# A two-layer graph network: one unrolled pipeline for the second layer's projection, weights folded into the context, gather indices converted once

## The edit

`project` becomes straight-line code for 25 tiles with rings of a few buffers, stores each tile on its own, and drops the second copy of the transposed rows and the copy of the normalised rows; GpSimd's two additions go, ScalarE scales the residual instead, `x * (1 + rstd) - mean * rstd`, and the output bias is added by VectorE in `attend`. In `attend`, key features are multiplied with the 128 value columns of their own half and a column of ones, not with all 257; the context is multiplied once by the output weights, so that a round applies one product where it applied two after the denominator's; the reciprocal is taken in two halves. The first round that applies the context stands outside the loop. In both edge stages one activation converts all gather indices into the unused fourth column of `sorted_edges`, and the gathers are straight-line code that waits for TensorE itself. Declarations are left out below, and so are longer removed stretches of `project`, which the kernel above shows.

```diff
-                with g.Fori(0, ROUNDS) as r:
-                    for s in range(EB):
-                        if s % QT == 0:
-
-                            g.wait_ge(staged[s // QT], r + 1)
-                            g.sem_inc(begun, 1)
-                        g.indirect_dma_start(
-                            out=rows[:, s, :], out_offset=None, in_=k.xn_d,
-                            in_offset=bass.IndirectOffsetOnAxis(ap=idx[:, s // QT, s % QT:s % QT + 1], axis=0))\
-                            .then_inc(landed[s], 16)
+                g.wait_ge(indexed, 1)
+                for t in range(ET):
+                    s = t % EB
+                    if t >= EB and s % QT == 0:
+                        g.wait_ge(summed, 1 + t - EB + QT)
+                    g.indirect_dma_start(
+                        out=rows[:, s, :], out_offset=None, in_=k.xn_d,
+                        in_offset=bass.IndirectOffsetOnAxis(ap=k.edges[:, t, 3:4].bitcast(I32), axis=0))\
+                        .then_inc(landed[s], 16)
 
             @block.scalar
             def _(sc):
-                def stage(tile, quarter):
-                    sc.activation(idx[:, quarter, :], k.edges[:, bass.ds(tile, QT), 0], ACT.Copy)\
-                        .then_inc(staged[quarter], 1)
-
-                for quarter in range(3):
-                    stage(quarter * QT, quarter)
+                sc.activation(k.edges[:, 0:ET, 3].bitcast(I32), k.edges[:, 0:ET, 0], ACT.Copy).then_inc(indexed, 1)
...
-                        if s == 2:
-                            sc.wait_ge(summed, 1 + r * EB)
-                            stage(r * EB + 3 * QT, 3)
-                        if s in (6, 10, 14):
-                            quarter = s // QT - 1
-                            sc.wait_ge(summed, 1 + r * EB + (quarter + 1) * QT)
-                            stage(r * EB + EB + quarter * QT, quarter)
...
-                g.memset(vv[:, :, D:D + 1], 1.0).then_inc(blank, 1)
+                g.memset(vv[:, :, :, 128:129], 1.0).then_inc(blank, 1)
                 g.memset(zero[:, :], 0.0).then_inc(blank, 1)
-                with g.Fori(0, ROUNDS) as r:
-                    for s in range(EB):
-                        if s % QT == 0:
-
-                            g.wait_ge(staged[s // QT], r + 1)
-                            g.sem_inc(begun, 1)
-                        g.indirect_dma_start(
-                            out=rows[:, s, :], out_offset=None, in_=k.xj_d,
-                            in_offset=bass.IndirectOffsetOnAxis(ap=idx[:, s // QT, s % QT:s % QT + 1], axis=0))\
-                            .then_inc(landed[s], 16)
+                for t in range(ET):
+                    s = t % EB
+                    if t >= EB and s % QT == 0:
+                        g.wait_ge(summed, 1 + t - EB + QT)
+                    g.indirect_dma_start(
+                        out=rows[:, s, :], out_offset=None, in_=k.xj_d,
+                        in_offset=bass.IndirectOffsetOnAxis(ap=k.edges[:, t, 3:4].bitcast(I32), axis=0))\
+                        .then_inc(landed[s], 16)
...
-                        sc.activation(vv[:, 0:n, 0:D], pV[0:P, 0:n * D].rearrange("p (u c) -> p u c", u=n), ACT.Copy)\
+                        sc.activation(vv[:, 0:n, :, 0:128].rearrange("p u i c -> p (u i) c"),
+                                      pV[0:P, 0:n * D].rearrange("p (v c) -> p v c", c=128), ACT.Copy)\
                             .then_inc(v_ready, 1)
...
+                def weight_step(s):
+
+                    if s == 4:
+                        sc.wait_ge(ctx_turned, 1)
+                        sc.activation(flat(ctxT), pX[:, 0:KD * 128], ACT.Copy).then_inc(ctxT_ready, 1)
+                    if s == 8:
+                        sc.wait_ge(cw_mm, 1)
+                        sc.activation(flat(cw), pX[:, :], ACT.Copy).then_inc(cw_ready, 1)
...
-                        if s == 2:
-                            sc.wait_ge(summed, 1 + r * EB)
-                            stage(r * EB + 3 * QT, 3)
-                        if s in (6, 10, 14):
-                            quarter = s // QT - 1
-                            sc.wait_ge(summed, 1 + r * EB + (quarter + 1) * QT)
-                            stage(r * EB + EB + quarter * QT, quarter)
                         step(s)
 
-                for quarter in range(3):
-                    stage(quarter * QT, quarter)
                 with sc.Fori(0, KV) as r:
                     tiles_of_round(r, lambda s: key_step(r, s, 2))
                 tiles_of_round(KV, lambda s: key_step(KV, s, 1))
-                with sc.Fori(0, TB) as m:
+                tiles_of_round(KV + 1, lambda s: (weight_step(s), mix_step(0, s)))
+                with sc.Fori(1, TB) as m:
...
+                    if s == 12:
+                        x = k.x_all[:, bass.ds(r * 2, n), :]
+                        v.wait_ge(added, 1 + r * EB + s)
+                        v.tensor_tensor(x, x, w["m1_bp"][0:P, :].unsqueeze(1).broadcast_to([P, n, D]), ALU.add)\
+                            .then_inc(bp_added, 1)
+                        v.wait_ge(bp_added, r + 1)
...
                     if s == 10:
-                        v.wait_ge(mix_mm, 1 + m + 1)
-                        v.tensor_scalar(flat(inv), pM[1][:, 0:KD * Q2], 1e-6, None, ALU.max).then_inc(inv_ready, 1)
-                    if s == 11:
-                        v.wait_ge(inv_ready, m * 2 + 1)
-                        v.reciprocal(flat(inv), flat(inv)).then_inc(inv_ready, 1)
-                    if s == 12:
-                        v.wait_ge(inv_ready, m * 2 + 2)
-                        v.tensor_tensor(flat(mix), pM[0][:, 0:KD * Q2], flat(inv), ALU.mult).then_inc(mix_ready, 1)
+                        v.wait_ge(den_mm, m + 1)
+                        v.tensor_scalar(flat(inv), pM[:, 0:KD * Q2], 1e-6, None, ALU.max).then_inc(inv_ready, 1)
+                    for i in range(KD):
+                        if s == 11 + i:
+                            v.wait_ge(inv_ready, m * 3 + 1)
+                            v.reciprocal(inv[:, i, :], inv[:, i, :]).then_inc(inv_ready, 1)
+                    if s == 13:
+                        v.wait_ge(inv_ready, m * 3 + 3)
+                        v.tensor_tensor(flat(q), flat(q), flat(inv), ALU.mult).then_inc(qn_ready, 1)
                     if s == 15:
                         dst = k.x_all[:, bass.ds(m * 2, 2), :]
-                        v.wait_ge(y_mm, m + 1)
+                        v.wait_ge(y_mm, 1 + m + 1)
...
-                                last = nc.tensor.matmul(pc[i][:, 0:D + 1], kk[:, u, i * 128:(i + 1) * 128], vv[:, u, :],
+                                last = nc.tensor.matmul(pc[i][:, 0:129], kk[:, u, i * 128:(i + 1) * 128], vv[:, u, i, :],
...
+                def weight_step(s):
+
+                    if s == 2:
+                        pe.wait_ge(ctx_ready, 2 * HEADS)
+                        for i in range(KD):
+                            last = nc.tensor.transpose(pX[:, i * 128:(i + 1) * 128], k.ctx[:, i, 0, :], k.ident[:, :])
+                        last.then_inc(ctx_turned, 1)
+                    if s == 6:
+                        pe.wait_ge(ctxT_ready, 1)
+                        for i in range(KD):
+                            last = nc.tensor.matmul(pX[:, i * D:(i + 1) * D], ctxT[:, i, :], w["m1_WpT"][:, i, :],
+                                                    start=True, stop=True)
+                        last.then_inc(cw_mm, 1)
...
-                        pe.wait_ge(mix_ready, 1 + m)
-                        for j in range(2):
-                            for i in range(KD):
-                                last = nc.tensor.matmul(pM[j][:, i * Q2:(i + 1) * Q2], k.ctx[:, i, j, :], q[:, i, :],
-                                                        start=True, stop=True)
-                        last.then_inc(mix_mm, 1)
+                        for i in range(KD):
+                            last = nc.tensor.matmul(pM[:, i * Q2:(i + 1) * Q2], k.ctx[:, i, 1, :], q[:, i, :],
+                                                    start=True, stop=True)
+                        last.then_inc(den_mm, 1)
                     if s == 15:
-                        pe.wait_ge(mix_ready, 1 + m + 1)
+                        if first:
+                            pe.wait_ge(cw_ready, 1)
+                        pe.wait_ge(qn_ready, m + 1)
                         pe.wait_ge(y_added, 1 + m)
                         for u in range(2):
                             for i in range(KD):
-                                last = nc.tensor.matmul(pY[0:P, u * D:(u + 1) * D], mix[:, i, u * P:(u + 1) * P],
-                                                        w["m1_WpT"][:, i, :], start=i == 0, stop=i == KD - 1)
+                                last = nc.tensor.matmul(pY[0:P, u * D:(u + 1) * D], q[:, i, u * P:(u + 1) * P],
+                                                        cw[:, i, :], start=i == 0, stop=i == KD - 1)
```

(193 more changed lines are left out.)

82 lines of the change are left out of this document (10 added, 72 removed).

## The program it belongs to

```python
# layer 1; row = src, col = dst of each edge
xn = layernorm(x)
x0_i, x0_j = leaky(xn @ W1 + b1), leaky(xn @ W2 + b2)
a1, a2 = x0_i @ wa1 + ba1[0], x0_j @ wa2 + ba2[0]
att = sigmoid(a1[row] + a2[col])
out = segment_sum(att[:, None] * x0_j[col], row) + xn
# linear attention over all nodes, 8 heads of 32
q, k, v = elu(xn @ Wq.T) + 1, elu(xn @ Wk.T) + 1, xn @ Wv.T
D_inv = 1 / maximum(q . sum(k), 1e-6)
context = k.T @ v                       # per head
mix = (q @ context) * D_inv @ Wproj.T + bproj
x = x + out + mix
```

## The kernel as it stood

| what | before |
|---|---|
| median of the runs | 2576.84 us |
| the profiled execution, its time and its span | 2578.02 us, 2576.1 us |
| busy: TensorE, VectorE, ScalarE, GpSimd | 1869.8, 1514.3, 967.7, 1642.2 us |
| layer 0 gathers, first to last start | 310.4 to 829.9 us |
| first row of `project` normalised | 1287.21 us |
| layer 1 gathers, first to last start | 1411.4 to 1972.7 us |
| last edge product of layer 1 starts | 1989.7 us |
| gathers of expert rows, in straight-line code (L1643): 75 | 77.8 us busy, 22.2 us of "issue" before them |
| GpSimd in `attend`, waiting for indices: rounds of keys, rounds that apply | 19.7, 31.6 us |
| VectorE in the rounds that apply, waiting for the mixed rows (L934) | 28.1 us, 13 times |

### Its profile

How to read it: one execution, slowest core, us unless ns; L and a number is a source line. 1 busy time by engine, 2 the same in 40 slices (tenths; PEclk the granted TensorE clock), 3 DMA queues, 4 the chain that set the end, 5 groups by cost and what they waited for, 6 DMA issues and landing times. The chain is left out here.

```text
span 2576.1 us, 41311 instructions
## 1 busy us (share of the span) xinstructions
PE 1869.8 (73%) x9788; PEld 1492.7 (58%) x9788; DVE 1514.3 (59%) x3384; ACT 967.7 (38%) x2260; POOL 1642.2 (64%) x1586
## 2 busy tenths in 40 slices
PE   1699777777777982999075777777776509999980
PEld 0588543433444882999064555555554409999980
DVE  8999565555555231665765555576677406666653
ACT  0688300000000331665332554544443206666640
POOL 1677677777776004887522776777664168888866
PEclk9999798788776985999577888888888559999995
DMA  8211133333335002665101333333334136666644
GB/s 315 67 48 46 55 105 105 105 105 105 105 104 96 1 0 102 234 240 181 52 21 37 109 103 95 100 108 99 94 94 65 48 115 237 228 251 226 250 150 140
DMA packets 128972, 305.42 MB, mean 119 GB/s; under 512 B 34338, under 2 KB 79226, under 8 KB 116267
## 3 DMA queue, kind: packets, MB, share of 16 engines
q0 software_dynamic: 52736, 130.85, 18.5%
q1 hardware_dynamic: 59680, 157.15, 17.1%
q10 hardware_dynamic: 16520, 17.01, 2.0%
HBM read 252.05 MB, written 46.46 MB: 116 GB/s over the span
## 5 line engine op out<-in xcount | busy, mean ns | idle before, releaser
L823 POOL DMA_INDIRECT edge_rows<-xj_d,gather_idx x416 | 396.0, 952 | 167.1 <-issue 115.8
L591 POOL DMA_INDIRECT edge_rows<-xn_d,gather_idx x416 | 393.8, 947 | 138.1 <-issue 124.8
L763 PE MATMUL p_part<-edge_rows,one_hot 128*125 128x256 f32 x832 | 326.6, 503 | 135.9 <-DVE node_sums L680 67.0
L1487 POOL TENSOR_TENSOR w_lo_e<-w_raw_early,w_hi_e 128x512 fp32r<-128x512 f32 x288 | 367.5, 1298 | 53.4 <-ACT w_hi_e L1441 51.4
L1020 PE MATMUL p_part<-edge_rows,one_hot 128*125 128x256 f32 x832 | 274.8, 456 | 136.2 <-DVE one_hot L892 102.8
L763 PEld LDWEIGHTS p_part<-edge_rows,one_hot 128*125 128x125 f32 x832 | 160.6, 230 | 289.7 <-DVE one_hot L634 169.9
L1020 PEld LDWEIGHTS p_part<-edge_rows,one_hot 128*125 128x125 f32 x832 | 161.5, 214 | 230.7 <-DVE one_hot L892 205.5
L680 DVE TENSOR_TENSOR node_sums<-node_sums,p_part 125x256 f32 x416 | 174.9, 420 | 196.9 <-PE p_part L763 194.3
L350 POOL DMA_INDIRECT edges_d<-w_raw_early,edge_pos x175 | 168.0, 960 | 119.2 <-DVE edge_pos L440 62.3
L1522 DVE CAST h_hi_e<-p_H_e 128x512 fp32r<-128x512 f32 x192 | 132.8, 691 | 188.5 <-ACT p_H_e L1458 188.5
L1458 ACT ACTIVATE p_H_e<-p_H_e,bias_up_e 128x256 f32<-128x256 f32 x384 | 156.0, 446 | 202.7 <-PE p_H_e L1559 117.0
(11 more groups left out here) (320 smaller groups left out, 4208.1 us busy)
## 6 DMA issues: line engine op xcount, KB each, us to landing
w_raw_early<-in_f_w SPq DMA_DIRECT2D x74, 1024.0 KB, 7.1
w_raw_e<-in_f_w SPq DMA_DIRECT2D x24, 1024.0 KB, 5.3
rows_e<-rows_d SPq DMA_DIRECT2D x50, 256.0 KB, 4.4
rows_d<-zero_rows SPq DMA_DIRECT2D x24, 512.0 KB, 10.4
y_d<-out_rows_e ACTq DMA_DIRECT2D x48, 256.0 KB, 8.3
edge_rows<-xn_d,gather_idx POOLq DMA_INDIRECT x416, 2.7
edge_rows<-xj_d,gather_idx POOLq DMA_INDIRECT x416, 2.8
bias_down_e<-in_f_b SPq DMA_DIRECT2D x48, 128.0 KB, 6.3
```

The costliest lines, as they stand in the source:

```text
L591: g.indirect_dma_start(out=rows[:, s, :], out_offset=None, in_=k.xn_d, in_offset=bass.IndirectOffsetOnAxis(ap=idx[:, s // QT, s % QT:s % Q ...
L763: nc.tensor.matmul(part[s % 4][0:P, 0:D], hot[:, s, :], rows[:, s, 0:D], start=True, stop=True).then_inc(summed, 1)
L823: g.indirect_dma_start(out=rows[:, s, :], out_offset=None, in_=k.xj_d, in_offset=bass.IndirectOffsetOnAxis(ap=idx[:, s // QT, s % QT:s % Q ...
L1487: g.tensor_tensor(part(lo[p][slot][:, :], p, q), part(raw[p][slot], p, q), part(hi[p][slot][:, :], p, q).bitcast(F32), ALU.subtract).then_ ...
```

## Timing with the edit

New time over old: 0.9727, so faster.

The changed kernel takes 2505.3 us (median of four runs, 2504.26 to 2507.89) against 2575.65 us before, a ratio of 0.9727 (95% interval 0.971 to 0.9744): 70 us less. The profiled execution took 2504.81 us, its span is 2503.1 us against 2576.1 us.

What follows compares the result with a forecast made beforehand. The prediction took GpSimd's gathers, 1.25 us each, to pace both edge stages, and about half of `project` to be something other than TensorE's cadence. Sum: 2577 - 43 - 38 = 2496 us, range 2474 to 2525.

Steps and rivals of the forecast that it cites:

- 43 us in the projection: In `project`: removing GpSimd's additions and the four restarts takes the 25 tiles from 115 us to 72 us, 43 us less.
- 38 us in layer 1's edge stage: In layer 1's edge stage: 38 us of a possible 48 us gained, from 51.3 us of index waits and the consumers' trail.
- GpSimd's additions cost about 5 us a round: In `project`: GpSimd's additions to the residual, about 5 us in each of 5 rounds, go; they stretch two VectorE operations a round.
- Each restart begins with 5.6 us of waiting for the store: In `project`: every later round begins with 5.6 us of waiting for the store of five tiles; the four restarts go.
- 72 us, with 10 us to fill and drain: In `project` after the change: 25 tiles at 2.5 us each plus 10 us to fill and drain, 72 us.
- ScalarE's waits held up the gathers: In layer 1: ScalarE's in-order waits for TensorE, which drained the chain four times a round, go.
- The rounds that apply the context keep part of their waits: In layer 1: about 16 us of VectorE work and the mixed-rows wait, near 20 us of gathers, keep part of the waits.
- TensorE loses a product per round: In layer 1's edge stage: TensorE has one product less per round; no separate size given.
- The consumers' trail of 17 us behind the last gather would shrink toward 10: At the end of layer 1: consumers trail by 17 us against 10 in layer 0, counted within the possible 48 us.
- Nothing in layer 0, and no cost of straight-line gathers: Layer 0 already runs at 1.25 us a gather, so gains nothing; straight-line gathers should keep 0.30 us of issue.
- The prediction's way to a slower kernel: In both edge stages: late-fetched straight-line code adds 0.2 us to each of 832 gathers, about 2660 us; chance of slower 0.03.

## Afterwards

### Why the prediction was nearly right: one stage under-sized, one over-sized

The time was forecast at 2496 us with a range of 2474 to 2525, and 2505.3 us was measured. The gain was put at 43 us in the projection and 38 us in layer 1's edge stage; the traces show 54.5 and 17.7 us. The two misses, 11.5 us too little and 20.3 us too much, have opposite signs and hide each other in the sum: that it came within 10 us is in part luck.

**The main cause: the projection.** With the new projection alone the kernel took 2524.9 us against 2577.2, so 52 of the 70 us are there, and the time from its first transpose to the first gather went from 123.6 to 69.6 us (69.1 in the changed kernel). The parts, by that stretch:

| step | stretch | gain |
|---|---|---|
| kernel before | 123.6 us | |
| without GpSimd's two additions | 99.4 us | 24.2 |
| and the five rounds in straight-line code, drains kept | 98.5 us | 0.9 |
| and a second buffer for the store | 89.0 us | 9.5 |
| the change: one pipeline of 25 tiles, each stored alone | 69.1 us | 19.9 |

- *GpSimd's additions cost about 5 us a round.* Right, and the largest single part. Two VectorE operations a round lasted 2.65 and 3.10 us where others took 0.42, while GpSimd ran two additions of 2.9 us. With only the additions left out all last 0.42 us and the kernel is 24.5 us faster. The Trainium skill, SBUF — State Buffer, section "SBUF: two separate sides", says that a VectorE operation with two SBUF inputs and a GpSimd operation that reads SBUF exclude each other from a shared port pair, each for a whole instruction; the trace agrees, with 0.42 us grown to as much as 3.10 us. GpSimd looked harmless in the profile: it waited 83.7 us for its inputs and nobody waited for it.
- *Each restart begins with 5.6 us of waiting for the store.* The wait was real and only part of it was on the path: with a second buffer a restart is 2.4 us shorter. A wait in VectorE's row is worth only what it makes TensorE, the pace-maker, wait: 11.7 us in the stage with one buffer and 3.6 us with two. The restarts as a whole were under-sized. With 25 us for the additions the sum leaves 43 - 25 = 18 us for four of them; a round without the additions lasts 18.2 us, five tiles at 2.42 us are 12.1 us, and four times the 6.1 us between is 24 us.
- *72 us, with 10 us to fill and drain.* The term that was mis-sized. From the first normalised tile at 1285.9 to the start of the last operation at 1352.0 us are 66.1 us, 60.5 us of it tiles, so filling and draining took 5.6 us. And the way from there to the first gather was left out of the sum: 8.9 us before and 3.5 us after. From the issue of the last store to the next stage's first instruction it is 8.1 us with five tiles in the store (644.5 KB) and 3.2 us with one (128.9 KB); the size of that store was not tried by itself. The first 6 us are the restarts' miss seen from the other side; with the 5.4 us of the second they make up the 11.5 us by which the stage beat the forecast.

**The edge stage.** The forecast was 38 of a possible 48 us; 17.7 came.
- *ScalarE's waits held up the gathers.* Right for the rounds that build keys. With the new gathers alone, and nothing else changed, 13 rounds fell from 276.1 to 261.5 us, where 208 gathers at 1.25 us are 260, and the kernel from 2577.2 to 2563.4 us.
- *The rounds that apply the context keep part of their waits.* Right in kind and far too small in size. They went from 22.75 to 22.18 us and not toward 20. The prediction set 16 us of VectorE work beside 20 us of gathers and expected only a part of the waits to stay. The 16 us were right (157.5 us in the 220 us of ten rounds), but the work is not spread over the round: the two reciprocals, 3.4 us, stand between the denominator and the output product, and TensorE, the last edge tile and the freeing of slots all queue behind them. With the reciprocals left out a round takes 20.51 us and the kernel 20.2 us less, about what the forecast had too much. That run takes away 3.4 us of VectorE's work as well as the place where it stands; that VectorE and TensorE (160.6 us) were both busy in under three quarters of those 220 us speaks for the place. The change cut the reciprocal in two and left it where it was.
- *TensorE loses a product per round.* True, and worth little: the new gathers alone bring 15.8 of the stage's 17.7 us, which leaves 2 us by the traces and 4 by the medians of the kernels, not clear of the noise.
- *The consumers' trail of 17 us behind the last gather would shrink toward 10.* It did not: it was 17.0 us and is 17.3 us. Without the reciprocals it is 14.5 us.

**Nothing in layer 0, and no cost of straight-line gathers.** Both right: 519.5 and 519.4 us. The prediction's way to a slower kernel was straight-line gather code that arrives late. The 832 gathers kept their 0.95 us, and those of layer 0 their 1.25 us spacing. The Trainium skill, Runtime: NRT & Kernel Launch, section "Instruction fetch mechanics", says that straight-line code is fetched ahead and that its cost is mostly hidden; the trace agrees, with these 519.5 and 519.4 us for the 416 gathers of layer 0.

What stays open: of the last 19.9 us in the table, 5.7 are the shorter way out (9.2 us with two buffers, from the last tile's operation to the first gather, against 3.5 us). The other 14.2 us, 3.5 us for each of four restarts, are put down to draining and refilling at a lower clock; that was not tried by itself. What the traces show is the lower clock: in a refill TensorE was granted 0.50 before (1311 to 1318 us) and 0.54 with two buffers (1322 to 1325 us), against 1.00 throughout 1296 to 1346 us after the change. The same step also drops ScalarE's two copies and moves work between VectorE and ScalarE; a tile in mid-round took 2.42 us with them and without. The full ring of waits in a later round was read from the timeline, and only its reciprocals were taken out. And `attend` with old code (once with the bias added there) lasted between 573.7 and 581.6 us in five profiles, so parts below some 4 us aren't to be read from single traces.

### What to carry to other kernels

When an operation's mean in the profile is twice its usual time, look at its single durations and at what GpSimd does in those microseconds: work "off the path" on GpSimd can stretch VectorE's, and here it was worth 24 us of 2577. A wait on an engine is worth what it makes the pace-making engine wait, so follow it there before it enters a sum. And before a stage is called bound by its steady producer, check for a serial stretch inside each round: a busy share well below one says nothing about 3.4 us that everything else queues behind.

### What the runs showed of the hardware that was not expected

The output product of a later round, eight matmuls, takes 3.67 us in the changed kernel and 1.99 us without the reciprocals. The windows view of the changed kernel over it:

```profile
1801.90:1805.40 3.50, 3.44 (x8) 2.71 (x9) 1.23 (x5) 0.00 (x0) 1.77 (x2) 0.53 0.42 116
```

and without the reciprocals:

```profile
1803.70:1805.50 1.80, 1.80 (x8) 1.57 (x9) 1.26 (x4) 0.47 (x2) 1.50 (x2) 1.00 0.31 87
```

The granted clock is 0.53 in one and 1.00 in the other, near half and full speed (1.2 and 2.4 GHz). In the 5.0 us ahead of the product TensorE had worked 1.40 us in the changed kernel and 3.43 us without the reciprocals; for the rest it had mostly waited for VectorE, 2.05 us last in the one and 1.12 us in the other. It is so in nearly all of the 13 rounds: the product takes 3.67 to 3.78 us in every one of the changed kernel, and 1.96 to 1.99 us in all but the last without the reciprocals. So 3.4 us of reciprocals come with 1.7 us more on TensorE. The Trainium skill, TensorE: Matmul & The Clock Gate, section "What's actually happening", says that a gate sets the clock by how busy TensorE has lately been; the two rows agree.

A VectorE operation on 25 elements per partition took 3.75 us at the head of `project` before the change and takes 4.31 us after it. Timeline of VectorE in the changed kernel:

```profile
1281.14 0.19 DVE L223 TENSOR_TENSOR ln_tmp<-ln_tmp 125x25 f32<-125x25 f32 x1
1281.36 4.31 DVE L224 TENSOR_SCALAR ln_tmp<-ln_tmp 125x25 f32<-125x25 f32 x1
1285.71 0.19 DVE L225 TENSOR_TENSOR ln_rstd<-ln_rstd,ln_tmp 125x25 f32<-125x25 f32 x1
```

GpSimd's fill of 32 partitions ran from 1280.21 us for 5.43 us, and this operation ended when the fill did (so it did before, at 1286.3 us), while the operation with two inputs just before it, under the same fill, took 0.19 us.

Without the reciprocals the spacing of the gathers stayed at 20.51 us a round and not at 20.0, with one gather of 1.37 to 1.44 us in each of 11 rounds where the others take 0.95 (one at 1803.01 us, beside a VectorE multiplication of 0.67 us). That is about the half microsecond by which those rounds exceed 16 gathers of 1.25 us; no run was made on it.
